# Layer norms of a two-layer vision tower: one pass per token tile, and residuals added by identity matmuls

## What was changed

The subtraction and the multiplication become one VectorE instruction per tile (two operations with a scalar per partition), and each tile is transposed as soon as it is written. The deviations and reciprocals of a norm are made in two parts (`NORM_PARTS`), and each bank of transposes has its own count in the semaphore. The norms behind the attentions read the sum in PSUM: an identity matmul (`tokens_kept`) puts `h` into the bank into which the attention accumulates, and ScalarE copies the sum to `h` after the norm (`keep_h`). In the third norm five tiles are normalized before the last tile's tokens are there. The fills go from (4, 8, 8, 13) to (1, 7, 0, 8).

```diff
-    NORM_FILL, SLICES_FILL, SOFTMAX_FILL = (4, 8, 8, 13), (6, 6, 6, 0), (8, 0, 0, 0, 8, 4)
+    NORM_FILL, SLICES_FILL, SOFTMAX_FILL = (1, 7, 0, 8), (6, 6, 6, 0), (8, 0, 0, 0, 8, 4)
+    NORM_PARTS = [((0, n), (n, NT)) for n in (3, 3, NT - 1, 3)]
+    RESIDUAL_BANK = (2, 3)
...
 ScalarE
-                if k > 0:
+                if k in (1, 3):
                     tables(ACT.Sqrt)
-                act.wait_ge(s["ln_mv"], (k + 1) * NT)
-                nc.scalar.activation(std[:, :].unsqueeze(2), lmv[:, :, 1:2], ACT.Sqrt, bias=EPSC[:, 0:1]).then_inc(s["ln_std"], 1)
+                for lo, hi in NORM_PARTS[k]:
+                    act.wait_ge(s["ln_mv"], k * NT + hi)
+                    nc.scalar.activation(std[:, lo:hi].unsqueeze(2), lmv[:, lo:hi, 1:2], ACT.Sqrt, bias=EPSC[:, 0:1]).then_inc(s["ln_std"], 1)
...
-            def keep_h():
-                act.wait_ge(s["ln_cen"], 1)
-                evac(h[:, :, :], bank[3][:, 0:NT * D].rearrange("p (t d) -> p t d", t=NT)).then_inc(s["h_upd"], 1)
+            def keep_h(k, b_):
+                act.wait_ge(s["ln_xn"], (k + 1) * NT)
+                evac(h[:, :, :], bank[b_][:, 0:NT * D].rearrange("p (t d) -> p t d", t=NT)).then_inc(s["h_upd"], 1)
...
-            layernorm(0, keep_h)
+            layernorm(0)
+            keep_h(0, 3)
...
             layernorm(1, folded_third)
+            keep_h(1, RESIDUAL_BANK[0])
...
             evac(blocked(xS[0:D, 0:FIRST]), own(bank[6][0:D, :], 2 * FULL)).then_inc(s["x_hi"], 1)
+            keep_h(3, RESIDUAL_BANK[1])
...
 VectorE
-                nc.vector.tensor_tensor(xc[:, :, :], src, lmv[:, :, 0:1].to_broadcast([P, NT, D]),
-                                        ALU.subtract).then_inc(s["ln_cen"], 1)
-                dve.wait_ge(s["ln_std"], k + 1)
-                nc.vector.reciprocal(rstd[:, :], std[:, :]).then_inc(s["ln_rstd"], 1)
-                dve.wait_ge(s["ln_rstd"], k + 1)
-                dve.wait_ge(s["ln_cen"], k + 1)
-                nc.vector.tensor_tensor(xn[:, :, 0:kept], xc[:, :, 0:kept], rstd[:, :].unsqueeze(2).to_broadcast([P, NT, kept]),
-                                        ALU.mult).then_inc(s["ln_xn"], 1)
+            def normalized(k, part, src, kept=D):
+                lo, hi = NORM_PARTS[k][part]
+                dve.wait_ge(s["ln_mv"], k * NT + hi)
+                dve.wait_ge(s["ln_std"], 2 * k + part + 1)
+                nc.vector.reciprocal(rstd[:, lo:hi], std[:, lo:hi]).then_inc(s["ln_rstd"], 1)
+                dve.wait_ge(s["ln_rstd"], 2 * k + part + 1)
+                for t in range(lo, hi):
+                    nc.vector.tensor_scalar(xn[:, t, 0:kept], src[:, t, 0:kept], lmv[:, t, 0:1], rstd[:, t:t + 1],
+                                            ALU.subtract, ALU.mult).then_inc(s["ln_xn"], 1)
...
-            def residual(ps):
-                nc.vector.tensor_tensor(h[:, :, :], h[:, :, :], ps[:, 0:NT * D].rearrange("p (t d) -> p t d", t=NT),
-                                        ALU.add).then_inc(s["h_upd"], 1)
...
             dve.wait_ge(s["ao_ps"], 1)
-            residual(bank[5])
-            layernorm(1, folded_odd, D - 1)
+            layernorm(1, tokens_of(bank[RESIDUAL_BANK[0]]), folded_odd, D - 1)
...
+                    if i == NT + 2:
+                        normalized(2, 0, h)
...
-            layernorm(2)
+            normalized(2, 1, h)
+            rest_turned(2)
 
             dve.wait_ge(s["late"], LATE)
             mask_attention(1)
             dve.wait_ge(s["ao_ps"], 2)
-            residual(bank[5])
-            layernorm(3)
+            layernorm(3, tokens_of(bank[RESIDUAL_BANK[1]]))
+            rest_turned(3)
...
 TensorE
+            def tokens_kept(layer):
+                if layer:
+                    pe.wait_ge(s["h_ffn"], NT)
+                mm_(bank[RESIDUAL_BANK[layer]][:, 0:NT * D], ident[:, :], h[:, :, :].rearrange("p t d -> p (t d)"), True, False)
+
             def layernorm(k):
                 keep_clock(7, NORM_FILL[k])
-                pe.wait_ge(s["ln_xn"], k + 1)
                 if k == 1:
                     pe.wait_ge(s["x_one"], 1)
-                    for t in range(NT):
-                        last = tr(bank[4 + t // FULL][0:D, t % FULL * P:(t % FULL + 1) * P], xn[:, t, :], P)
-                    last.then_inc(s["x_copy"], 1)
                 for t in range(NT):
-                    last = tr(bank[6 + t // FULL][0:D, t % FULL * P:(t % FULL + 1) * P], xn[:, t, :], P)
-                last.then_inc(s["ln_ps"], 1)
+                    if k == 2 and t == NT - 1:
+                        tokens_kept(1)
+                    pe.wait_ge(s["ln_xn"], k * NT + t + 1)
+                    cols = slice(t % FULL * P, (t % FULL + 1) * P)
+                    if k == 1:
+                        copied = tr(bank[4 + t // FULL][0:D, cols], xn[:, t, :], P)
+                    last = tr(bank[6 + t // FULL][0:D, cols], xn[:, t, :], P)
+                    if t in (FULL - 1, NT - 1):
+                        if k == 1:
+                            copied.then_inc(s["x_copy"], 1)
+                        last.then_inc(s["ln_ps"], 1)
...
-            keep_clock(4, 2)
             pe.wait_ge(s["bn_st"], NT)
+            tokens_kept(0)
...
             def up(n):
+                if n == 1:
+                    pe.wait_ge(s["h_upd"], 3)
```

More of the change, by code:

```diff
@@ L162, in vit_tower_kernel @@
         h = sb("h", [P, NT, D])
-        xc = sb("xc", [P, NT, D])
         lstats = sb("lstats", [P, NT, 6])
@@ L247, in vit_tower_kernel @@
             wT_ps wT_sb ab_ps ab_sb pick gram_ps gram_even gram_odd ws_ps ws_sb ws_hi ws_lo rt wvo_ps wvo_sb vo_ps vo_hi vo_sb l1_ps l1_sb l1b_ps l1b_sb
-            ln_st ln_mv ln_cen ln_std ln_rstd ln_xn ln_ps ln_xT
+            ln_st ln_mv ln_std ln_rstd ln_xn ln_ps ln_xT
             k_ps q_ps v_ps k_max k_sub k_exp k_sum k_rec k_sm q_sb v_sb sm_ps sm_sb vexp_d vexp_p lam_ps bn_st bn_mv bn_std
@@ L378, in layernorm @@
             def layernorm(k, while_waiting=lambda: None):
-                if k > 0:
+                if k in (1, 3):
                     tables(ACT.Sqrt)
-                act.wait_ge(s["ln_mv"], (k + 1) * NT)
-                nc.scalar.activation(std[:, :].unsqueeze(2), lmv[:, :, 1:2], ACT.Sqrt, bias=EPSC[:, 0:1]).then_inc(s["ln_std"], 1)
+                for lo, hi in NORM_PARTS[k]:
+                    act.wait_ge(s["ln_mv"], k * NT + hi)
+                    nc.scalar.activation(std[:, lo:hi].unsqueeze(2), lmv[:, lo:hi, 1:2], ACT.Sqrt, bias=EPSC[:, 0:1]).then_inc(s["ln_std"], 1)
                 tables(ACT.Silu if k == 3 else ACT.Exp)
                 while_waiting()
-                act.wait_ge(s["ln_ps"], k + 1)
+                act.wait_ge(s["ln_ps"], 2 * k + 1)
                 if k == 1:
-                    for c0, b_, n in ((0, 6, 2 * FULL), (FIRST, 7, REST)):
+                    for j, (c0, b_, n) in enumerate(((0, 6, 2 * FULL), (FIRST, 7, REST))):
+                        act.wait_ge(s["ln_ps"], 2 * k + 1 + j)
                         for half in range(2):
@@ L554, in _ @@
                     if i == NT + 2:
+                        tables(ACT.Sqrt)
                         folded_layer1()
@@ L688, in _ @@
             fill(snT[:, :, :, :, HW:SL], 0.0, "late")
-            pool.wait_ge(s["ln_ps"], 1)
+            pool.wait_ge(s["ln_ps"], 2)
             nc.gpsimd.memset(xn[:, :, D - 1:D], 1.0).then_inc(s["x_one"], 1)
@@ L785, in moments @@
                 nc.vector.bn_aggr(lmv[:, t, :], lstats[:, t, :]).then_inc(s["ln_mv"], 1)
[L787 to L794, removed]
-                    for t in range(NT):
[L796 to L800, removed]
-                nc.vector.tensor_tensor(xc[:, :, :], src, lmv[:, :, 0:1].to_broadcast([P, NT, D]),
-                                        ALU.subtract).then_inc(s["ln_cen"], 1)
-                dve.wait_ge(s["ln_std"], k + 1)
-                nc.vector.reciprocal(rstd[:, :], std[:, :]).then_inc(s["ln_rstd"], 1)
-                dve.wait_ge(s["ln_rstd"], k + 1)
-                dve.wait_ge(s["ln_cen"], k + 1)
-                nc.vector.tensor_tensor(xn[:, :, 0:kept], xc[:, :, 0:kept], rstd[:, :].unsqueeze(2).to_broadcast([P, NT, kept]),
-                                        ALU.mult).then_inc(s["ln_xn"], 1)
-                while_waiting()
-                if k != 1:
-                    dve.wait_ge(s["ln_ps"], k + 1)
-                    cp(blocked(xT[0:D, FIRST:FIRST + REST * HW]), own(bank[7][0:D, :], REST)).then_inc(s["ln_xT"], 1)
@@ L814, in _, with tokens_of @@
-            layernorm(0)
+            def tokens_of(ps):
+                return ps[:, 0:NT * D].rearrange("p (t d) -> p t d", t=NT)
+            def normalized(k, part, src, kept=D):
[7 more added lines that the diff above has]
+                                            ALU.subtract, ALU.mult).then_inc(s["ln_xn"], 1)
@@ new lines, in layernorm @@
+            def layernorm(k, src, while_waiting=lambda: None, kept=D):
+                for t in range(NT):
```

(34 more changed lines are left out.)

## The computation

```python
def _layernorm(x, axis=-1, eps=1e-05):
    m = jnp.mean(x, axis=axis, keepdims=True)
    v = jnp.var(x, axis=axis, keepdims=True)
    return (x - m) / jnp.sqrt(v + eps)
...
h = _L0_tok_ref(x, L0_tok_W, L0_tok_b)
h = jnp.concatenate([jnp.broadcast_to(cls_tok, (h.shape[0], 1, h.shape[2])), h], axis=1)
h = h + _L0_attn_ref(_layernorm(h, axis=-1), ...)   # softmax over tokens, batch norm of lam
h = h + _L0_ffn_ref(_layernorm(h, axis=-1), ...)    # 8 heads, 64 slices, slice attention
h = h + _L1_attn_ref(_layernorm(h, axis=-1), ...)   # masked relu attention
h = h + _L1_ffn_ref(_layernorm(h, axis=-1), ...)    # 16 experts, top 2, silu(h1) * h2
```

## Where the time went without the edit

| | us |
|---|---|
| median of 3 runs (194.36 to 194.91) | 194.41 |
| profiled execution | 193.83 |
| its span on the core | 192.1 |
| TensorE matmul busy | 165.2 (86%) |
| VectorE busy | 109.5 (57%) |
| ScalarE busy | 91.5 (48%) |
| GpSimd busy | 73.3 (38%) |
| chain that ended last: TensorE / VectorE / GpSimd | 55% / 18% / 12% |

### Profiler output for the unedited kernel

How to read it: one execution, slowest core, us unless ns; L and a number is a source line. 1 busy time by engine, 2 the same in 40 slices (tenths; PEclk the granted TensorE clock), 3 DMA queues, 4 the chain that set the end, 5 groups by cost and what they waited for, 6 DMA issues and landing times.

```text
span 192.1 us, 6062 instructions
## 1 busy us (share of the span) xinstructions
PE 165.2 (86%) x2498; PEld 130.9 (68%) x2498; DVE 109.5 (57%) x299; ACT 91.5 (48%) x200; POOL 73.3 (38%) x157
## 2 busy tenths in 40 slices
PE   6699899987888767999999896988898799999940
PEld 5488778876457656977778685976787567667630
DVE  2124682697875869478786746121437964675630
ACT  1341644105557665378676652214555465556510
POOL 7786037001157034313433412597620000556330
PEclk9999995699999999999999999999999999999995
DMA  5921218990000000000000000000000000000001
GB/s 148 219 60 23 43 24 178 201 173 2 5 0 3 0 3 0 3 3 3 3 3 5 3 3 3 0 3 2 3 0 0 0 3 0 2 3 0 0 5 29
DMA packets 9800, 5.60 MB, mean 29 GB/s; under 512 B 5099, under 2 KB 9195, under 8 KB 9773
## 3 DMA queue, kind: packets, MB, share of 16 engines
q1 hardware_dynamic: 9270, 4.37, 11.9%
q10 hardware_dynamic: 502, 0.85, 1.8%
HBM read 5.08 MB, written 0.14 MB: 27 GB/s over the span
## 4 chain that ended last, share of the span: by engine, by line
PE 55%; DVE 18%; POOL 12%; issue 5%; ACT 3%; DMA 2%; ACTq 1%; POOLq 0%; DVEq 0%
PE bank L1127 48%; DVE umax L994 4%; PE bank L1134 4%; PE bank L1131 3%; DVE usum L1000 3%; POOL w1l L713 2%; POOL w2l L713 2%; DMA rowbias<-in_L_tok_b_dram 2%; DVE smax L937 2%; DVE pT L979 1%; POOL maskb L618 1%; POOL causal L618 1%; POOL w2h L708 1%; POOL w1h L708 1%; POOL rev L618 1%
## 5 line engine op out<-in xcount | busy, mean ns | idle before, releaser
L1127 PE MATMUL bank<-ident 128*128 128x128 f32 x206 | 30.6, 299 | 4.2 <-POOL ident L621 1.6
L1127 PEld LDWEIGHTS bank<-ident 128*128 128x128 f32 x206 | 27.0, 206 | 7.6 <-issue 2.9
L1060 DVE TENSOR_TENSOR region<-region,bank 128x306 f32<-128x306 f32 (+1 forms) x32 | 13.9, 437 | 11.5 <-ACT region L582 11.4
L727 POOL TENSOR_TENSOR etx<-etx,urec 128x272 f32<-128x272 f32 x16 | 10.4, 650 | 25.4 <-DVE urec L1002 25.3
L349 ACT ACTIVATE region<-bank 128x306 f32<-128x306 f32 (+1 forms) x19 | 8.6, 455 | 15.9 <-PE bank L1127 8.7
L582 ACT ACTIVATE region<-bank 128x306 f32<-128x306 f32 (+1 forms) x32 | 12.8, 399 | 7.0 <-PE bank L1127 6.7
L754 POOL TENSOR_TENSOR total<-total,region 128x306 f32<-128x306 f32 x13 | 11.0, 844 | 8.5 <-DVE region L1108 7.9
L517 ACT ACTIVATE fe<-bank 128x512 f32<-128x512 f32 x16 | 9.5, 595 | 9.8 <-PE bank L1131 9.6
L719 POOL TENSOR_TENSOR sw<-sexp,srec 128x512 f32<-128x512 f32 x6 | 6.3, 1043 | 20.4 <-DVE srec L950 20.4
L497 ACT ACTIVATE region<-bank,imgmask 128x512 f32<-128x512 f32 (+1 forms) x17 | 11.5, 687 | 5.3 <-PE bank L1127 5.3
L1000 DVE TENSOR_REDUCE usum<-fe 128x8 f32<-128x512 f32 x16 | 10.8, 676 | 5.1 <-ACT fe L517 5.1
(11 more groups left out here) (259 smaller groups left out, 387.8 us busy)
## 6 DMA issues: line engine op xcount, KB each, us to landing
w<-in_L_ffn_w_dram SPq DMA_DIRECT2D x5, 512.0 KB, 8.2
region<-in_x_dram ACTq DMA_DIRECT2D x3, 256.0 KB, 6.8
region<-in_x_dram SPq DMA_DIRECT2D x3, 256.0 KB, 5.4
region<-in_L_tok_W_dram SPq DMA_DIRECT2D x1, 192.0 KB, 3.4
wfx_a<-in_L_ffn_W_fx_dram SPq DMA_DIRECT2D x1, 128.0 KB
wx_a<-in_L_ffn_W_x_dram SPq DMA_DIRECT2D x1, 128.0 KB
wout<-in_L_ffn_W_out_dram SPq DMA_DIRECT2D x1, 128.0 KB, 2.5
out_dram<-xn SPq DMA_DIRECT2D x1, 63.8 KB
```

The source lines that it names most:

```text
L727: nc.gpsimd.tensor_tensor(mine, mine, urec[:, t % 2, p, :].unsqueeze(2).unsqueeze(3).to_broadcast([128, H, 2, N]), ALU.mult).then_inc(s["u ...
L1060: nc.vector.tensor_tensor(hid[:, n % HIDS, 0:w], silu[:, n % SILUS, 0:w], bank[2 + n % 2][:, 0:w], ALU.mult).then_inc(s["e_hid"], 1)
L1127: return nc.tensor.matmul(o, l, r, start=start, stop=stop)
```

## A guess before measuring

Around the norms a serial chain (attention result, VectorE, transposes, copies out) was taken to bound the kernel. Savings of 1.0 + 0.15 + 0 + 1.0 = 2.15 us gave 192.3 us, range 191.0 to 193.9.

## Measured

Change in run time: +3.7%.

The changed kernel took 199.31 us (median of 4, 198.23 to 200.25) against 194.38 us for the kernel before (median of 4, 193.43 to 194.91). The medians are 2.5% apart, and the ratio on record is 1.0372, interval 1.0303 to 1.0441: slower by either. A ratio, here and in the experiments, compares undisturbed executions alone and a median takes in all, so the two need not agree. The profiled execution took 199.27 us, its span is 197.4 us (192.1 before).

The account below looks back on a forecast made before the run.

Parts of the forecast that it names:

- The sum without a clock term: Over the four norms: 1.0 + 0.15 + 0 + 1.0 = 2.15 us saved, so 192.3 us.
- The way to come out slower: Half clock around second attention and first experts, third norm's fills gone: some 4 us, giving 196; slower overall 0.07.
- The size of a one-tile pass: Second norm on VectorE: six small passes at 0.14 us each, 0.86 in all; with a second reciprocal about 0.5 more.
- First norm: At the first norm: ScalarE's deviation still waits behind another copy, so only about 0.15 us shorter.
- Second norm: Second norm: residual add (0.55) and subtraction (0.56) leave VectorE, transposes run behind the tiles; 1.0 us shorter.
- Third norm: Third norm: over 1 us shorter by itself, but the second attention's mask waits for GpSimd; counted 0.
- Fourth norm: Fourth norm: add and subtraction leave, eight fills and tile-wise transposes; copy about 1.0 us earlier relative to the attention.

## Review

### Why the prediction was wrong

The main cause of the slowdown is not the new way of norming but the cut of the first norm's fills, the matmuls of the identity that nobody reads, from four to one. With it TensorE's granted clock, which ran at 2.4 GHz up to 23.8 us, fell to 1.2 GHz there and stayed until 40.9 us; before it had been at 1.2 GHz only from 29.8 to 36.6 us. Two opposite runs show it. The old kernel with only that count changed took 199.91 us, ratio 1.0336. The new kernel with only that count put back took 195.37 us, ratio 1.0003. The old kernel with all four new counts and none of the new code took 201.61 us, more than the changed kernel's 199.31. All twelve executions with one fill in the first norm took 198.23 us or more, at a granted clock of 0.948 of full or less over the span; of the 34 of the old kernel beside these runs two did.

- **The sum without a clock term.** The prediction took all durations at the clock that the old trace showed and counted the cut of the first norm's fills at nothing; so it came to 192.3 us. This step failed. The first projection went from 0.90 to 1.62 us, the fold of the slice weights from 2.26 to 3.99, and the way from the first projection to the scaled queries grew by 4.34 us, which is most of the 4.9 that the median rose. The Trainium skill, "TensorE: Matmul & The Clock Gate", section "What's actually happening", says that the throttled state is the default and activity releases it; by that rule the fills are what they were named for, and the traces agree: the stretch from 24 to 30 us is at 0.98 to 1.00 with four fills and at 0.50 to 0.55 with one, in either code. What followed fits it less well: from 24 to 36 us TensorE was busy for 11.54 of 12 us and the clock stayed at 0.50.
- **The way to come out slower.** A half clock was named as the strongest such way, with 196 us (slower as a whole had a chance of 0.07), but placed around the second attention and the first experts, for want of the third norm's fills. The mechanism was right and the place was wrong: it came at the first norm. The place that was named did lose some clock: 146.8 to 150.1 us ran at half, and the second attention's last matmuls took 1.54 us where they had taken 0.92; from its mask to the fourth norm the changed kernel needed 0.63 us more. Putting the third norm's eight fills back as well gave 195.44 us, against 195.37 with the first norm's alone. In its trace the clock fell at 141.4 us all the same, before the fourth norm's fills began at 143.6, so such a loss comes without the third norm's cut and ahead of the fourth's. It is not there in the one trace of the new kernel with all the old counts; its cause in the new code stays open.
- **The size of a one-tile pass.** They were priced at the pace of the statistics, 0.14 us. They take 0.28 each (three in 0.84 or 0.85). Six of them, 1.7 us, and a second reciprocal replace one subtraction and one multiplication of 0.56 each. So VectorE's chain inside a norm became longer, not shorter, and only the overlap with the transposes and the lost residual add work for the change.
- **First norm.** Forecast 0.15 us shorter, measured 0.67 longer; in the new kernel with all four old fill counts, at full clock, 0.55 longer. There was no add to save here, and the passes cost more than the overlap gives.
- **Second norm.** Forecast 1.0 us shorter, measured 0.64, and 0.63 with the old fill counts. The mechanism was right and its terms were off. The six passes and two reciprocals cost 1.25 us more than the one multiplication and one reciprocal, not 0.5; leaving out the add and the subtraction saved 0.83 us, not 1.11; and the cast followed the last pass 1.04 us sooner, where the forecast left about 0.43 for that overlap.
- **Third norm.** Forecast to be hidden behind GpSimd's late masks, and it was: the copy out of the last tiles came 0.91 us earlier relative to the mask of the second attention, and the wait for GpSimd grew by the same 0.91, from 2.60 to 3.51 us. With the old fill counts it was not hidden: eight fills held the transposes back, the mask waited for TensorE instead, and the norm cost 0.17 us more than in the old code.
- **Fourth norm.** Forecast 1.0 us shorter, measured 0.32 in the changed kernel, where the fills ran partly at half clock (0.146 us each instead of 0.118), and 0.14 with the old fill counts. The add and the subtraction left, but VectorE's part of this norm, from its start to the last pass, still took 3.56 us where it had taken 3.15.

With the old fill counts, and so with the clock as it was, the new code saves -0.55 + 0.63 - 0.17 + 0.14 = 0.05 us of the 2.15 that were forecast: it took 194.9 us where the old kernel took 194.47, which these runs can't tell from no change. What it is worth at full clock with its own lower counts, as the forecast had it, no run shows.

### What to carry to other kernels

A matmul that nobody reads may be what holds the clock for the work behind it (here half clock for 17.1 us instead of 6.8): before fills are cut because a chain got tighter, compare the granted clock after the cut, stretch by stretch, and try the cut by itself on the old code. One pass per tile pays only if the pass costs about its share of the whole, or if the overlap that it allows gives back more: here a 64-column pass took 339 ns and a 384-column one 559, and six passes of 1.7 us in all replaced two of 1.1. And what is saved in front of another engine's longer chain, here GpSimd's masks, turns into waiting.

### What the hardware showed that was not expected

A VectorE instruction over 64 columns costs far more than a sixth of one over 384, and how much depends on its kind. Groups by shape, mean ns of one after the comma, of the changed kernel and then of the one before:

```profile
L805 DVE TENSOR_SCALAR xn<-bank,lmv,rstd 128x64 f32<-128x64 f32 x12 | 3.4, 339 | 0.1
...
L805 DVE TENSOR_SCALAR xn<-h,lmv,rstd 128x64 f32<-128x64 f32 x6 | 1.6, 325 | 0.1
...
L993 DVE TENSOR_TENSOR h<-hb,bank 128x64 f32<-128x64 f32 x5 | 1.0, 197 | 2.6 <-PE bank L1135 2.4 <-issue 0.2
```

```profile
L807 DVE TENSOR_TENSOR xn<-xc,rstd 128x384 f32<-128x384 f32 x3 | 1.7, 559 | 0.1
```

A pass with two scalars per partition over 64 columns took 339 ns from PSUM and 325 from SBUF (neighbours overlap: twelve kept the engine busy for 3.4 us, 0.28 each); an add of two tiles of the same 64 columns, one of them in PSUM, took 197; a pass over six times the columns took 559. The Trainium skill, "VectorE: DVE Perf Modes", section "The perf-mode tier table", has float32 `tensor_scalar` at up to twice the pace of `tensor_tensor` from SBUF and at the same pace from PSUM, for 2048 elements. At 64 columns this trace shows the opposite order, 339 against 197 ns with an operand in PSUM, and little between the two memories; a `tensor_tensor` of that size from SBUF alone is not in it.

The clock can also stay low while TensorE is hardly ever idle: in the changed kernel it stood at 0.50 from 24 to 36 us, with 5.60 and 5.94 us busy in the two six-microsecond stretches. So a busy TensorE alone did not bring the full clock back here, whatever released it at 40.9 us. Nor is the clock the same in every execution of one kernel: the kernel before had 0.943 to 0.991 of full over the span in the executions beside the experiments, so a single trace says little about a short late dip.
